# Attention kernel: folding the outputs by plain transposes and a VectorE pair sum, and splitting the weights' low halves over two engines ahead of x

### Which function is being tuned?

```python
def _L0_conv_ref(x, w_qkv, b_qkv, w_out, b_out, gamma1, beta1, gamma2, beta2):
    xp = jnp.transpose(x, (0, 2, 3, 1))
    xn = _layernorm(xp, gamma1, beta1)
    q, k, v = jnp.split(xn @ w_qkv + b_qkv, 3, axis=-1)
    q, k, v = (to_heads(q), to_heads(k), to_heads(v))
    attn = jax.nn.softmax(jnp.einsum('bhqd,bhkd->bhqk', q, k) * scale, axis=-1)
    o = jnp.einsum('bhqk,bhkd->bhqd', attn, v)
    o = jnp.transpose(o, (0, 2, 1, 3)).reshape(b, f, t, c)
    o = _layernorm(o, gamma2, beta2)
    o = o @ w_out + b_out
    return jnp.transpose(o + xn, (0, 3, 1, 2))
...
x = x + _L0_conv_ref(_gn(x), ...)
```

### Which lines change?

The four turns of a block are now plain transposes of `ot` against the 128x128 identity, which fill a whole bank (4 x 128 columns); `fold` is gone. The denominators go to the other bank of the maxima (columns 0 to 3). VectorE adds the two 64-column halves with a reduction over pairs, writes the sums into PSUM beside the denominators, takes the reciprocals and then multiplies. The fold waits for both banks of the maxima. For the last block of a batch the two banks are those of the running sum and of the weighted values. At the start the weights are loaded before x, and their low halves are computed by GpSimd (k = 0, 2) and VectorE (k = 1, 3), each with its own semaphore.

```diff
 BANK_ACC = 7
-BANK_FOLD = BANK_MX[0]
+BANK_FOLD, BANK_DEN = BANK_MX
...
-        fold = sb("fold", [P, DH])
...
-        w_in, w_hi, w_lo, w_out = [sem(f"w_in{k}") for k in range(NK)], sem("w_hi"), sem("w_lo"), sem("w_out")
+        w_in, w_hi, w_lo, w_out = [sem(f"w_in{k}") for k in range(NK)], sem("w_hi"), [sem(f"w_lo{k}") for k in range(NK)], sem("w_out")
...
-        fold_full = sem("fold_full")
+        fold_full, sum_ready = sem("fold_full"), sem("sum_ready")
...
                     sp.dma_start(xb[:, k, :], x_v[bass.ds(b + ahead, 1), :, k, :].rearrange("o p t -> (o p) t")).then_inc(x_in[k], 16)
-            load_x(0, 0)
             for k in range(NK):
                 sp.dma_start(w_all[:, k, 0:3 * C], w_v[:, k, :]).then_inc(w_in[k], 16)
                 sp.dma_start(w_all[:, k, 3 * C:4 * C], wo_v[:, k, :]).then_inc(w_in[k], 16)
+            load_x(0, 0)
             for k in range(NK):
-                sp.wait_ge(w_lo, k + 1)
+                sp.wait_ge(w_lo[k], 1)
                 for half, tile in enumerate((w_all_h[:, k, :].bitcast(F32), w_all[:, k, :])):
...
                 nc.gpsimd.tensor_tensor(xb[:, :, w], xb[:, :, w], gb[:, :, w], ALU.add).then_inc(z_ready, 1)
-            for k in range(NK):
+            for k in range(0, NK, 2):
                 pool.wait_ge(w_hi, k + 1)
-                nc.gpsimd.tensor_tensor(w_all[:, k, :], w_all[:, k, :], w_all_h[:, k, :], ALU.subtract).then_inc(w_lo, 1)
+                nc.gpsimd.tensor_tensor(w_all[:, k, :], w_all[:, k, :], w_all_h[:, k, :], ALU.subtract).then_inc(w_lo[k], 1)
             for t in range(3):
...
                     nc.vector.tensor_tensor(into, total, p, ALU.add).then_inc(acc_ready, 1)
-            def take_fold(h, q, stores, direct=False, bank=BANK_FOLD):
+            def take_fold(h, q, stores, direct=False, bank=BANK_FOLD, den=BANK_DEN):
                 dve.wait_ge(fold_full, h * NT + (q + 1))
-                src = ps[:, bank, 0:4 * (DH + 1)].rearrange("p (t c) -> p t c", c=DH + 1)
-                nc.vector.reciprocal(rden[:, :], src[:, :, DH]).then_inc(rden_ready, 1)
+                halves = ps[:, bank, :].rearrange("p (t a c) -> p t c a", a=2, c=DH)
+                o_sum = ps[:, den, DH:5 * DH].rearrange("p (t c) -> p t c", c=DH)
+                nc.vector.tensor_reduce(o_sum, halves, op=ALU.add, axis=AX.X).then_inc(sum_ready, 1)
+                nc.vector.reciprocal(rden[:, :], ps[:, den, 0:4]).then_inc(rden_ready, 1)
+                dve.wait_ge(sum_ready, h * NT + (q + 1))
                 dve.wait_ge(rden_ready, h * NT + (q + 1))
                 if not direct:
                     dve.wait_ge(o_out[q % 2], stores + 16 * (q // 2))
                 dest = ob[:, q * 4:(q + 1) * 4, C - DH:C] if direct else o_st[:, q % 2, :, :]
-                nc.vector.tensor_tensor(dest, src[:, :, 0:DH],
+                nc.vector.tensor_tensor(dest, o_sum,
                                         rden[:, :].rearrange("p (t o) -> p t o", o=1).to_broadcast([P, 4, DH]),
...
             dve.wait_ge(const_ready, 1)
-            nc.vector.tensor_tensor(fold[:, :], ident[:, 0:DH], ident[:, DH:P], ALU.add).then_inc(fold_ready, 1)
             nc.vector.tensor_tensor(bias_y[:, :], par[:, 1, :], par[:, 4, :], ALU.add).then_inc(bias_ready, 1)
...
                 lo.then_inc(xl_ready, 1)
+            for k in range(1, NK, 2):
+                dve.wait_ge(w_hi, k + 1)
+                nc.vector.tensor_tensor(w_all[:, k, :], w_all[:, k, :], w_all_h[:, k, :], ALU.subtract).then_inc(w_lo[k], 1)
             for k in range(NK):
...
                 output_norm(b, 2)
-                take_fold(b * HEADS + (HEADS - 1), NT - 1, 0, direct=True, bank=BANK_ACC)
+                take_fold(b * HEADS + (HEADS - 1), NT - 1, 0, direct=True, bank=BANK_ACC, den=BANK_PV)
                 for half in range(2):
...
                                  start=True, stop=True).then_inc(mx_full, 1)
-            def fold_output(slot, q, bank=BANK_FOLD):
+            def fold_output(slot, q, bank=BANK_FOLD, den=BANK_DEN):
...
                 for i in range(4):
-                    o, w = i * (DH + 1), slice(i * P, (i + 1) * P)
-                    nc.tensor.matmul(ps[:, bank, o:o + DH], ot[:, w], fold[:, :], start=True, stop=True)
-                    last = nc.tensor.matmul(ps[:, bank, o + DH:o + DH + 1], acc[:, q % 2, w], ones[:, :],
-                                            start=True, stop=True)
+                    w = slice(i * P, (i + 1) * P)
+                    nc.tensor.transpose(ps[:, bank, w], ot[:, w], ident[:, :])
+                    last = nc.tensor.matmul(ps[:, den, i:i + 1], acc[:, q % 2, w], ones[:, :], start=True, stop=True)
                 last.then_inc(fold_full, 1)
...
                 if folds(slot, u):
-                    pe.wait_ge(mx_free[0], slot.mx_half + steps_before(slot, u))
+                    for i in range(2):
+                        pe.wait_ge(mx_free[i], slot.mx_half + steps_before(slot, u))
                     fold_output(slot, FOLD[u])
...
             pe.wait_ge(const_ready, 2)
-            pe.wait_ge(fold_ready, 1)
             for i in range(2):
...
                         if (t, c) == (0, 0):
-                            fold_output(after, -1, bank=BANK_ACC)
+                            fold_output(after, -1, bank=BANK_ACC, den=BANK_PV)
                 if final:
...
```

More of the change, by code:

```diff
@@ L214, in program @@
         ps = ctx.enter_context(nc.psum_tensor("ps", [P, 8, W], F32))
-        const_set, const_ready, fold_ready, par_in = sem("const_set"), sem("const_ready"), sem("fold_ready"), sem("par_in")
+        const_set, const_ready, par_in = sem("const_set"), sem("const_ready"), sem("par_in")
         bias_ready = sem("bias_ready")
```

### What did one profiled run look like?

One profiled execution on the slowest core, in us unless ns is written; L12 is line 12 of the kernel. 1 busy time (PEld: TensorE's weight loads), 2 busy tenths in 40 slices (PEclk: granted clock), 3 DMA queues, 4 the chain that ended last, 5 costly groups with the idle time before them and its releaser, 6 DMA issues. The chain is left out here.

```text
span 3876.6 us, 62339 instructions
## 1 busy us (share of the span) xinstructions
PE 3635.1 (94%) x16432; PEld 2880.3 (74%) x16432; DVE 3223.5 (83%) x5438; ACT 2593.5 (67%) x3802; POOL 2665.0 (69%) x1104
## 2 busy tenths in 40 slices
PE   3999999998899999999889999999988999999988
PEld 1788888876578788887657888887765888888866
DVE  6888888887888888888778888888877888888884
ACT  2577777776367777777636777777753777777773
POOL 5677777785367777777446777777735777777772
PEclk8999999998899999999889999999988999999998
DMA  5221222221422221222142222221223222222122
GB/s 217 63 44 41 50 43 43 44 73 66 132 61 45 49 44 41 43 42 79 68 129 47 45 50 45 50 45 39 74 86 105 48 44 50 44 50 43 39 74 76
DMA packets 326332, 239.48 MB, mean 62 GB/s; under 512 B 225616, under 2 KB 250192, under 8 KB 322896
## 3 DMA queue, kind: packets, MB, share of 16 engines
q1 hardware_dynamic: 325968, 235.29, 23.8%
HBM read 86.02 MB, written 56.62 MB: 37 GB/s over the span
## 5 line engine op out<-in xcount | busy, mean ns | idle before, releaser
L437 POOL TENSOR_TENSOR pl<-probs,ph 128x1024 fp32r<-128x1024 f32 x1024 | 2449.5, 2402 | 864.5 <-ACT ph L548 858.2
L686 DVE TENSOR_REDUCE nm<-ps 128x1 f32<-128x512 f32 x2048 | 1387.8, 684 | 331.1 <-PE ps L997 326.8
L544 ACT ACTIVATE probs<-ps 128x512 f32<-128x512 f32 x2048 | 1109.4, 593 | 408.5 <-PE ps L1046 387.1
L548 ACT ACTIVATE ph<-probs 128x1024 fp32r<-128x1024 f32 x1024 | 1085.9, 1060 | 308.4 <-PE ps L1027 302.1
L1026 PE MATMUL ps<-ph,v_hl 128*128 128x512 f32 x2048 | 826.4, 404 | 39.7 <-ACT ot L524 24.2
L1045 PE MATMUL ps<-q_hh,k_hl 128*128 128x512 f32 x2048 | 815.8, 398 | 4.6 <-ACT probs L544 4.4
L1027 PE MATMUL ps<-pl,v_hl 128*128 128x512 f32 x2048 | 811.6, 396 | 0.0
L1046 PE MATMUL ps<-q_lm,k_h 128*128 128x512 f32 x2048 | 811.4, 396 | 0.0
L997 PE MATMUL ps<-k_hl,q_hh 128*128 128x512 f32 x2048 | 700.5, 416 | 51.7 <-DVE nm L686 27.6
L704 DVE TENSOR_TENSOR ps<-ps,probs 128x512 f32<-128x512 f32 x896 | 619.9, 692 | 34.7 <-ACT probs L544 31.7
L708 DVE TENSOR_TENSOR ps<-ps,probs 128x512 f32<-128x512 f32 x896 | 619.5, 691 | 8.6 <-DVE ps L704 0.5
(11 more groups left out here) (102 smaller groups left out, 2733.4 us busy)
## 6 DMA issues: line engine op xcount, KB each, us to landing
q_hh<-rs SPq DMA_DIRECT2D x224, 128.0 KB, 2.4
k_hl<-rs SPq DMA_DIRECT2D x224, 128.0 KB, 2.4
xb<-in_x_dram SPq DMA_DIRECT2D x16, 1024.0 KB, 8.3
w_halves<-w_scratch SPq DMA_DIRECT2D x128, 128.0 KB, 2.6
z_scratch<-xb SPq DMA_DIRECT2D x16, 1024.0 KB, 4.5
vt<-z_scratch SPq DMA_DIRECT2D x64, 256.0 KB, 3.0
out_dram<-vt SPq DMA_DIRECT2D x64, 256.0 KB, 3.2
k_h<-rs SPq DMA_DIRECT2D x112, 128.0 KB, 2.4
```

The lines of the kernel that those rows point to most:

```text
L437: nc.gpsimd.tensor_tensor(pl[:, u % 2, :], probs[:, u % 2, :], ph[:, u % 2, :], ALU.subtract).then_inc(pl_ready, 1)
L544: e = nc.scalar.activation(probs[:, u % 2, i * W:(i + 1) * W], ps[:, BANK_S[(2 * u + i + 64 * s) % 3], :], ACT.Exp, scale=SCALE).then_inc( ...
L548: nc.scalar.activation(ph[:, u % 2, :], probs[:, u % 2, :], ACT.Copy).then_inc(ph_ready, 1)
L686: nc.vector.tensor_reduce(nm4[:, q % 2, i, kc:kc + 1], ps[:, BANK_MX[n % 2], :], op=ALU.max, axis=AX.X, negate=True).then_inc(mx_free[n % ...
```

### How fast was the old version?

| | |
|---|---|
| Time, median of 3 runs | 3876.16 us (3875.38 to 3878.01) |
| Profiled execution, its own time / span | 3878.4 / 3876.6 us |
| Busy: TensorE, VectorE, ScalarE, GpSimd | 3635.1 (94%), 3223.5 (83%), 2593.5 (67%), 2665.0 (69%) us |
| Mean granted clock of TensorE | 0.967 |
| Fold products (L1009) x1024, products with ones (L1010) x1024 | 205.0 us, mean 282 ns; 174.3 us, mean 239 ns |
| Reduction of a maximum (L686), 128x512 from PSUM | mean 684 ns; x2048 |
| At the start: VectorE's group normalisation (L807), x4 | mean 3612 ns; over all 16, median 1340 ns |
| At the start: GpSimd's low halves of the weights (L454), x4 | 22.69 to 42.53 us, mean 4988 ns |
| First large product on the group-normalised x (L1145) | starts at 44.93 us |

### What was predicted before the run?

Bound by TensorE's own time and its wait for VectorE to empty the fold bank. From 3876 us, 10 us net gained at the folds and 4 at the start gave 3862; predicted 3863 us, range 3842 to 3886.

### Faster or slower?

Run time stayed within half a per cent, up by 0.18%.

The changed kernel takes 3885.33 us (median; 3883.46 to 3888.45), the kernel before, in the same sessions, 3879.34 us (3875.38 to 3881.22). The ratio is 1.0018, 95% interval 1.001 to 1.0026: slower by some 6 to 7 us, less than 0.2% but outside the noise. TensorE's busy time fell from 3635.1 to 3588.8 us, and VectorE's rose from 3223.5 to 3301.3 us. The mean granted clock of TensorE was 0.967 before and 0.969 after, so a lower clock is not what made the kernel slower.

The account below looks back on a forecast made before the run.

Parts of the forecast that it names:

- TensorE's saving: Fold of each query block: four plain transposes at 0.12 us replace fold products at 0.25 us, saving about 0.5 us.
- The second bank's wait: Start of each fold: it now waits for both maximum banks, the second cleared 0.1 to 0.3 us after the old start.
- VectorE's chain: From fold end to freed bank: adding the halves takes 0.68 us, so 0.73 us becomes about 1.35, 0.6 more.
- the slack in the blocks with four projection products: Some 55 blocks with four projection products before the next maximum product: about 0.2 us each stay gained, 11 us.
- the 24 blocks with six products: Blocks with six projection products in between, put at some 28: 0.3 us each gained, 8 us.
- The blocks that already waited: Blocks where TensorE already waits for VectorE's product (36, plus 8 in the last heads): about 0.2 us longer each, 9 us lost.
- The start: Kernel start: normalisations fall from 14.21 to 5.4 us, scale ready some 4 us later than 30.45; 4 us gained.
- The rival that was named: Most blocks: longer VectorE chain holds TensorE, 128 x 0.3 us lost against 4 gained, 3910 us; slower at all given 0.16.

### Why was the prediction wrong?

The main cause first. VectorE's pair sum, 0.70 us with 0.61 us from its start to the start of the reciprocals, lies between the end of the fold and the product that frees the bank, and the next maximum product on TensorE waits for that. It cancels the 0.56 us that TensorE saves in each fold (1.70 to 1.14 us), and the fold itself starts 0.15 us later in most blocks. In the commonest kind of block, 52 of 128, VectorE frees the bank 0.24 us later than before (2.99 in place of 2.75 us after the last product ahead of the fold), and 12.2 us are lost there. Without the pair sum the kernel took 3800.78 us in place of 3885.33, with half of it 3847.94 us, and in the blocks that wait the maximum product came earlier by the same 0.27 us by which the reduction was shorter. (Of the 84.5 us without the pair sum some 17 are, by an estimate from the granted clock, not the shorter chain but TensorE's clock, which was lower less often in the last heads.) With the fold alone changed the kernel took 8 us more than before (ratio 1.0019), with the start alone changed the same as before (1.0000, 0.999 to 1.0009).

The forecast was 3863 us, faster, 14 us under the kernel before; measured were 3885.33 us against 3879.34 us, 6 us over it. That 3885.33 us still lies at the edge of the stated range (3842 to 3886 us) is luck. The blocks are told apart by what TensorE does between the fold and the next maximum product: four projection products (52 blocks), six (24), a turn of v (28), nothing (16); in 8 no maximum product follows. Times without other word are counted from the start of the last product ahead of the fold. Step by step:

- **TensorE's saving: right in total, in part by luck.** Forecast were about 0.5 us a block, from 0.25 us for a fold product and 0.12 us for a transpose. The fold went from 1.70 to 1.14 us. A transpose between products with ones takes 0.15 us, not 0.12; but the step of the products with ones fell as well, from about 0.20 to 0.14 us, which was not forecast. The products with `fold` are 1024 instructions in the trace, the transposes 512 for the same 512 tiles. The Trainium skill, TensorE: Matmul & The Clock Gate, section Terms, says that loads and products on trn2 have a transpose mode that is four times faster for FP32. These rows come near it only when counted by the column (0.25 us for 64 columns, 0.12 to 0.15 us for 128, a factor of 3.3 to 4.2); the step as a whole became shorter by a factor of about two, and as each step has a load of 128x128 weights in it, they do not show what the mode alone gives.
- **The second bank's wait: right in size, and small.** Forecast were 0.1 to 0.3 us; the fold starts 0.15 us later in 76 of the blocks. Added alone to the old kernel it cost 12.7 us (3891.05 us, ratio 1.0038, 1.0024 to 1.0052). In the changed kernel about half of the 0.15 us is hidden: VectorE's running sum ends at 1.61 us and the pair sum starts at 1.69 us, so a fold that started 0.15 us sooner could bring the pair sum forward by some 0.08 us only (worked out from those two marks, not run).
- **VectorE's chain: right.** The time from the end of the fold to the freed bank was forecast 0.6 us longer, from 0.73 (counted only from the start of the reciprocals) to 1.35 us; measured from the fold's own end it went from 0.82 to 1.47 us, of which the reduction's step is 0.61 us. Net of the faster fold the bank is free 0.24 us later in the blocks with projection products, 0.15 us with a turn and 0.08 us with nothing between, against a forecast of about 0.2.
- **The step that failed: the slack in the blocks with four projection products.** The prediction gave them 11 us of gain, 0.2 us each in some 55 blocks (they are 52). They lost 12.2 us; the 23 us between the two are more than the whole miss (14 us faster forecast, 6 us slower measured). No row of such a block stood behind the 0.2 us; the block read at 499 us looks like one of these but has six products between, and there the maximum product starts 3.38 us after the last product ahead of the fold. In the 52 blocks with four it starts at 2.93 us, and VectorE was done at 2.75 us. With 0.18 us of room, 0.24 us more on VectorE turn a block without any wait into one with a wait. These timeline rows show it, one such block before:

```profile
475.42 0.42 DVE L722 TENSOR_TENSOR o_st<-ps,rden 128x256 f32<-128x256 f32 x1
475.80 0.39 PE L980 MATMUL ps<-xl,w_halves 128*128 128x512 f32 x1
...
476.03 0.39 PE L997 MATMUL ps<-k_hl,q_hh 128*128 128x512 f32 x1
```

and the same block after the change:

```profile
476.49 0.42 DVE L724 TENSOR_TENSOR o_st<-ps,rden 128x256 f32<-128x256 f32 x1
...
476.97 0.51 PE L1001 MATMUL ps<-k_hl,q_hh 128*128 128x512 f32 x1 [0.35 <-DVE o_st L724]
```

- **A price not in the sum: the restart.** A maximum product behind a wait is followed by the next product after 0.34 us, one behind other products after 0.23 us. In these 52 blocks the maximum product itself accounts for 8.3 us, but 12.2 us are lost by the next product with the probabilities, 0.08 us more each. In the 24 blocks with six products, which now wait a little as well (0.06 us after VectorE is done, 0.63 us before), 7.2 us gained shrink to 4.1; forecast were 8, from some 28 such blocks.
- **The blocks that already waited: right in sign, a little large.** Forecast were 9 us lost in 44 blocks; measured 3.3 + 4.1 = 7.4 us, in the 16 blocks with nothing between 1.2 us by the maximum products alone.
- **The last blocks of the batches: left out.** Where no maximum product follows, the shorter fold gains some 6 us in all, 1.2 us each in four blocks in which TensorE runs at its lower clock level and each step of the fold takes about twice as long.
- **The start: the mechanism right, the size wrong.** The four normalisations take 5.12 us in place of 14.21 once GpSimd is quiet, as forecast. But the scale was computed at 38.24 us and not near 34.5: VectorE's own two subtractions, beside GpSimd's, took 11.35 us (14.00 to 25.35) and held back the channel statistics. That left 1.3 us at the first large product, 0.5 us at the first fold, and nothing that the times can show, where 4 us were forecast (3877.89 us with the new start alone against 3878.38). The Trainium skill, SBUF — State Buffer, section Who interferes with whom, says that a VectorE instruction with two inputs in SBUF contends with a GpSimd instruction that reads SBUF, and calls the port pair that they share an exclusive lock. The trace agrees: the two on VectorE took 4.85 and 6.58 us, where a subtraction on VectorE of the same size with one input in PSUM took 2.29 us, and GpSimd's second took 6.54 us, where one that met nothing on VectorE took 4.51 us in the kernel before.
- **The rival that was named** (VectorE's longer chain holds TensorE in most blocks, 3910 us) was the right mechanism with too large a price: the wait now ends TensorE's idle time in 96 blocks (44 before), but such a block loses only 0.1 to 0.25 us where 0.3 was put, since the shorter fold pays for most of the pair sum, and the other kinds gain.

Nor was it VectorE's running sum ahead of the pair sum that held the chain: with the order turned the kernel took 3885.83 us, and VectorE waited 0.81 us for the last fold product.

### What carries over to other kernels?

Before a step is moved from TensorE to another engine behind which TensorE waits, find for each kind of iteration how far that engine's last result lies ahead of the instruction that needs it; here 0.18 us in the commonest kind and 0.63 us in the one that happened to be read decided the sign. Classify the iterations by what stands in the gap, count each kind, and read the slack of each from its own rows. The time saved on the producer counts only as far as the chain back from the consumer gets shorter: here 0.56 us saved and 0.61 us added lie on the same chain, and the later start came on top.

### What did the runs show of the hardware beyond that?

- VectorE's reduction over pairs from PSUM took 0.700 us for 512 elements read a partition (256 written) and 0.433 us for 256 (128 written): it follows the number of elements. The Trainium skill, PSUM — Partial Sum Buffer, section Specifications (TRN2), says that a VectorE instruction may take at most one tensor input from PSUM, which is why the two halves in one bank are added by a reduction; no run here shows that rule.
- Two subtractions of 128x2048 elements from SBUF on VectorE took 5.7 us each in the mean (11.35 us for both) beside two on GpSimd at 5.5 us (11.03 us); sharing the work between the two engines finished four in 13.2 us, against 19.8 us for four on GpSimd alone (22.69 to 42.53 us in the kernel before, there beside VectorE's normalisation).
- TensorE's first product behind a wait took 0.51 us in the record and 0.39 us without one, and the product behind it started 0.34 us after it in place of 0.23 us.
- TensorE's clock fell to its lower level (1.2 GHz in place of 2.4) for short stretches right behind waits in the last heads, and each product of 512 columns then stepped by 0.43 us in place of 0.23. The rows of one such place in the changed kernel, and its window (busy time by engine, then the granted clock, the DMA share and GB/s), which reads 0.53:

```profile
876.46 1.12 PE L1001 MATMUL ps<-k_hl,q_hh 128*128 128x512 f32 x2 [1.40 <-DVE ob L724]
877.38 0.63 PE L1048 MATMUL ps<-q_hh,k_hl 128*128 128x512 f32 x1
877.80 0.63 PE L1049 MATMUL ps<-q_lm,k_h 128*128 128x512 f32 x1
...
880.90 0.39 PE L1048 MATMUL ps<-q_hh,k_hl 128*128 128x512 f32 x1
```

```profile
876.40:880.00 3.60, 3.54 (x9) 2.77 (x10) 2.00 (x4) 1.19 (x2) 1.16 (x1) 0.53 0.55 196
```

The length of the wait alone does not decide it. In these blocks the waits are 1.39 to 1.51 us long in the changed kernel and 0.73 to 0.84 us in the kernel before, and in both the clock fell behind some of them and not behind others. With the pair sum left out it fell behind none, though in the first three batches they are 0.73 to 0.84 us again. What decides it stays open. It cost about as much before the change as after it (mean granted clock 0.95, 0.95, 0.95 and 0.97 over the last head of the four batches in both). But a saving in these blocks can be worth more than the shorter chain gives: without the pair sum 1.2 us a block, where the chain is 0.66 us shorter.
